# A two-layer graph kernel: ring slots by order of release, the last chunk whole, and the last two products interleaved

**Trace summary.** How to read it: one execution, slowest core, us unless ns; L and a number is a source line. 1 busy time by engine, 2 the same in 40 slices (tenths; PEclk the granted TensorE clock), 3 DMA queues, 4 the chain that set the end, 5 groups by cost and what they waited for, 6 DMA issues and landing times.

```text
span 799.9 us, 9057 instructions
## 1 busy us (share of the span) xinstructions
PE 756.0 (95%) x3346; PEld 614.4 (77%) x3346; DVE 551.9 (69%) x650; ACT 475.9 (60%) x1171; POOL 0.2 (0%) x4
## 2 busy tenths in 40 slices
PE   7998799999999897999999999999999999999994
PEld 5776687878778686878888888888888888877773
DVE  3775465747273543678666465988888889889994
ACT  5857474737171635414343245998988987576753
POOL 0000000000000000000000000000000000000000
PEclk8998999999999999999999999999999999999998
DMA  8929484645371906536545557999999999999860
GB/s 343 409 104 408 156 336 193 228 187 233 125 296 32 377 12 263 211 105 211 192 177 209 167 204 280 384 365 368 364 365 365 382 366 367 344 371 343 324 240 27
DMA packets 35531, 208.63 MB, mean 261 GB/s; under 512 B 3616, under 2 KB 8480, under 8 KB 11040
## 3 DMA queue, kind: packets, MB, share of 16 engines
q1 hardware_dynamic: 35200, 207.73, 68.1%
q10 hardware_dynamic: 288, 0.33, 0.1%
HBM read 205.95 MB, written 2.10 MB: 260 GB/s over the span
## 4 chain that ended last, share of the span: by engine, by line
PE 75%; DVE 11%; ACT 6%; DMA 6%; issue 2%; SPq 0%; ACTq 0%; DVEq 0%
PE accB L542 14%; PE accB L549 14%; PE accB L543 14%; PE accA L549 11%; PE accA L542 10%; PE accA L543 10%; DVE lo L343 6%; DMA raw<-in_adjT_b 5%; ACT hi L242 3%; ACT hi L247 2%; DVE rows L460 1%; ACT rows L283 1%; DVE stats L403 1%; PE nat L564 1%; PE nat L581 1%
## 5 line engine op out<-in xcount | busy, mean ns | idle before, releaser
L343 DVE TENSOR_TENSOR lo<-raw,hi 128x2048 fp32r<-128x2048 f32 x191 | 433.6, 2288 | 195.6 <-ACT hi L242 156.4
L242 ACT ACTIVATE hi<-raw 128x512 fp32r<-128x512 f32 x512 | 315.4, 620 | 128.3 <-DMA raw<-in_adjT_b 108.5
L542 PE MATMUL accA<-hi,x_hi 128*128 128x512 f32 x440 | 179.8, 409 | 22.6 <-ACT hi L242 22.6
L543 PE MATMUL accA<-hi,x_lo 128*128 128x512 f32 x440 | 176.8, 402 | 0.0
L247 ACT ACTIVATE hi<-raw 128x2048 fp32r<-128x2048 f32 x64 | 121.0, 1908 | 61.3 <-DMA raw<-in_adjT_b 61.3
L549 PE MATMUL accA<-lo,x_hi 128*128 128x512 f32 x440 | 122.7, 402 | 0.6 <-DVE lo L343 0.6
L542 PEld LDWEIGHTS accA<-hi,x_hi 128*128 128x128 f32 x440 | 85.3, 194 | 43.8 <-ACT hi L242 25.3
L542 PE MATMUL accB<-hi,v_hi 128*128 128x512 f32 x256 | 101.4, 396 | 0.8 <-DVE turned L399 0.8
L549 PEld LDWEIGHTS accA<-lo,x_hi 128*128 128x128 f32 x440 | 84.2, 193 | 22.7 <-DVE lo L343 4.2
L542 PE MATMUL accB<-hi,x_hi 128*128 128x512 f32 x256 | 100.9, 394 | 0.0
L543 PE MATMUL accB<-hi,v_lo 128*128 128x512 f32 x256 | 100.3, 392 | 0.0
(11 more groups left out here) (72 smaller groups left out, 366.1 us busy)
## 6 DMA issues: line engine op xcount, KB each, us to landing
raw<-in_adjT_b SPq DMA_DIRECT2D x127, 1024.0 KB, 5.9
raw<-in_adj_b SPq DMA_DIRECT2D x64, 1024.0 KB, 4.9
rows<-in_x_t SPq DMA_DIRECT2D x8, 256.0 KB, 10.1
rows<-in_xT_b SPq DMA_DIRECT2D x7, 256.0 KB, 11.9
out<-rows SPq DMA_DIRECT2D x7, 256.0 KB, 5.7
raw<-in_adjT_b SPq DMA_DIRECT2D x4, 256.0 KB, 5.7
rows<-in_xT_b ACTq DMA_DIRECT2D x1, 256.0 KB, 5.7
out<-rows SPq DMA_DIRECT2D x2, 128.0 KB, 1.8
```

Source lines behind the costliest of these rows:

```text
L242: last = nc.scalar.activation(hi[slot][:, t], raw[slot][:, t], ACT.Copy, accum_out=sums[:, TPB * K + t, C:C + 1])
L343: nc.vector.tensor_tensor(lo[slot][:], raw[slot][:], hi[slot][:], ALU.subtract).then_inc(s_lo, 1)
L542: nc.tensor.matmul(acc, r_hi[:, TPB * K + t], h[:, t], start=(first and t == 0), stop=False)
L543: nc.tensor.matmul(acc, r_lo[:, TPB * K + t], h[:, t], start=False, stop=False)
```

**Old kernel.**

- measured, median of 3: 801.25 us
- the profiled execution's own time: 801.91 us
- its span in the profile: 799.9 us
- TensorE matmul (PE) busy: 756.0 us, 95%
- TensorE weight load (PEld) busy: 614.4 us, 77%
- VectorE (DVE) busy: 551.9 us, 69%
- ScalarE (ACT) busy: 475.9 us, 60%
- moved by DMA: 208.63 MB, mean 261 GB/s
- mean granted TensorE clock: 0.976 of full
- chain that ended last: PE 75%, DVE 11%, ACT 6%, DMA 6%

**Computes.**

```python
def layer0(x):                       # U and Vt are both adj
    scale = sum(d_list * filt * d_list, axis=0)
    return adj @ (scale[:, None] * (adj @ (x @ weight))) + bias

def message(X, A, W):
    deg = sum(A, axis=1, keepdims=True)
    return (A / where(deg > 0, deg, 1.0)) @ X @ W

x = layernorm(x + layer0(x))
x = layernorm(x + message(x, adj, W_in) + message(x, adj.T, W_out))
```

**Change tried.** The order of loads in phases 1 and 2 stays. A load now takes the slot of the chunk that is released first: load n waits for n - 5 releases in all and takes the slot freed by release number n - 5; `slot_of` and `landed` are worked out from `rank` when the program is built. Phases 3 and 4 are one list: z2 for column blocks 0 to 3 with four accumulators, then z2 for column blocks 4 to 7 for the first four rows of blocks, then for each I from 0 to 3 y row I and a further row of z2, then y rows 4 to 7. Each z2 block's multiplication by W_out and each y row's by W_in are put at places of their own behind the last chunk. The last chunk is one product of twelve whole matmuls in place of two halves of twelve; what follows it is done in two halves, with the last tile scaled on VectorE and stored by itself. At the start the first block of x is loaded ahead of the first chunk, all by SyncE's queue, x W0 is issued two blocks ahead, and 18 warming matmuls replace 6. Cut diff:

```diff
-WARM = 6
+WARM = 18
...
-    ROWS4 = [3, 4, 2, 5, 1, 6, 0, 7]
+    HB = NB // 2
 
     phase1 = [((I + 1 + k) % NB, I) for I in range(NB) for k in range(NB)]
     phase2 = [(J, I) for I in range(NB - 2, -1, -1) for J in range(NB - 1, I, -1)]
-    phase3 = [(I, J) for J in range(NB) for I in range(NB - 1, -1, -1)]
-    phase4 = [(J, I) for I in ROWS4 for J in range(I + 1)]
+    z2_rows = [[("z2", I, J) for J in range(HB, NB)] for I in range(NB)]
+    y_rows = [[("y", J, I) for J in range(I + 1)] for I in range(NB)]
+    rest = [("z2", I, J) for I in range(NB - 1, -1, -1) for J in range(HB)] + sum(z2_rows[:HB], [])
+    for I in range(HB):
+        rest += y_rows[I] + z2_rows[HB + I]
+    rest += sum(y_rows[HB:], [])
     N1 = len(phase1)
     N2 = N1 + len(phase2)
-    N3 = N2 + len(phase3)
-    N4 = N3 + len(phase4)
-    chunks = phase1 + phase2 + phase3 + phase4
+    N4 = N2 + len(rest)
+    chunks = phase1 + phase2 + [c[1:] for c in rest]
+    is_z2 = [False] * N2 + [c[0] == "z2" for c in rest]
...
-    last4 = [n for n in range(N3, N4) if chunks[n][0] == chunks[n][1]]
+    last4 = [n for n in range(N2, N4) if not is_z2[n] and chunks[n][0] == chunks[n][1]]
+    last_z2 = [max(n for n in range(N2, N4) if is_z2[n] and chunks[n][1] == J) for J in range(NB)]
+    last_sum = [max(n for n in range(N2, N4) if is_z2[n] and chunks[n][0] // HB == k) for k in range(2)]
+
+    w_out_at = {last_z2[J] + 4 + (J - HB if J >= HB else 0): J for J in range(NB)}
+    w_in_at = {last4[I] + 3: I for I in range(NB - 1)}
+    assert not set(w_out_at) & set(w_in_at)
+    NAT_H, NAT_Y = {}, {}
+    for k, n in enumerate(sorted(list(w_out_at) + list(w_in_at))):
+        if n in w_out_at:
+            NAT_H[w_out_at[n]] = 3 * NB + k
+        else:
+            NAT_Y[w_in_at[n]] = 3 * NB + k
+    NAT_Y[NB - 1] = 5 * NB - 1
...
+    order = sorted(rank, key=rank.get)
+    slot_of, landed, landings = [], [], [0] * RING
+    for n in range(N4):
+        slot = n if n < RING else slot_of[order[n - RING]]
+        landings[slot] += 16 if n else 0
+        slot_of.append(slot)
+        landed.append(landings[slot])
...
-        acc4 = [accA[:, 0], accA[:, 1], accC[:, 0], accC[:, 1]]
+        z2_acc = [accC[:, 0], accC[:, 1], accB[:, 1], accB[:, 0]]
...
-                    sp.wait_ge(s_rel, rank[n - RING])
+                    sp.wait_ge(s_rel, n - RING + 1)
                 a, b = chunks[n]
-                src = adj_b if N2 <= n < N3 else adjT_b
-                sp.dma_start(raw[n % RING][:], src[a, b]).then_inc(s_raw[n % RING], 16)
-
-            def store(r, tiles):
-                I = ROWS4[r]
+                src = adj_b if is_z2[n] else adjT_b
+                sp.dma_start(raw[slot_of[n]][:], src[a, b]).then_inc(s_raw[slot_of[n]], 16)
+
+            def load_xT(n):
...
+            load_xT(0)
             J, I = chunks[0]
             for t in range(TPB):
                 sp.dma_start(raw[0][:, t], adjT_b[J, I, :, t]).then_inc(s_piece[t], 16)
+            load_xT(1)
             for n in range(1, N4):
-                if n < NB:
-                    b = chunks[n][0]
-                    sp.dma_start(rows[:, block_of(b)].rearrange("p t f -> p (t f)"), xT_b[b]).then_inc(s_xT[b], 16)
+                if n + 1 < NB:
+                    load_xT(n + 1)
...
+            sp.wait_ge(s_out, NB)
+            store(NB - 1, range(0, 2))
+            sp.wait_ge(s_out, NB + 1)
+            store(NB - 1, range(2, 3))
+            sp.wait_ge(s_fin, 1)
+            store(NB - 1, range(3, 4))
+            sp.wait_ge(s_st, 16 * (NB + 2))
...
+                act.wait_ge(s_rel, rank[last_z2[J]])
+                act.wait_ge(s_n, NAT_H[J] - 1)
+                nc.scalar.activation(turned[:, NAT_H[J] % 2], z2_acc[J % HB], ACT.Copy).then_inc(s_tz, 1)
...
+                if n + 1 in w_out_at:
+                    turn_h(w_out_at[n + 1])
                 for r in range(NB - 1):
+                    if n == last4[r] + 8:
+                        put_out(NB + r, r, range(TPB))
                     if n == last4[r] + 7:
-                        put_out(NB + r, r, range(TPB))
-                    if n == last4[r] + 6:
                         deviation(NB + r, slice(0, TPB))
-            act.wait_ge(s_rel, rank[N4 - 2])
-            act.wait_ge(s_ty, NB - 1)
-            nc.scalar.activation(part[:, NB - 2], acc4[(NB - 1) % 4], ACT.Copy).then_inc(s_lp, 1)
-            for h in range(2):
-                deviation(2 * NB - 1 + h, slice(2 * h, 2 * h + 2))
-                put_out(2 * NB - 1 + h, NB - 1, range(2 * h, 2 * h + 2))
+
+            act.wait_ge(s_rel, rank[N4 - 1])
+            act.wait_ge(s_n, NAT_Y[NB - 1] - 1)
+            for at in (slice(0, 2 * P), slice(2 * P, 4 * P)):
+                nc.scalar.activation(turned[:, 1, at], accA[:, 1, at], ACT.Copy).then_inc(s_lh, 1)
+            deviation(2 * NB - 1, slice(0, 2))
+            put_out(2 * NB - 1, NB - 1, range(0, 2))
+            deviation(2 * NB, slice(2, 4))
+            put_out(2 * NB, NB - 1, range(2, 3))
...
+                if n - 2 in w_out_at:
+                    h_block(w_out_at[n - 2])
+                for k in range(2):
+                    if n == last_sum[k] + 1:
+                        inverse(1, slice(HB * TPB * k, HB * TPB * (k + 1)))
                 for r in range(NB - 1):
+                    if n == last4[r] + 7:
+                        out_scale(NB + r, slice(0, TPB))
                     if n == last4[r] + 6:
-                        out_scale(NB + r, slice(0, TPB))
-                    if n == last4[r] + 5:
-                        out_block(NB + r, r, range(TPB), NAT_Y + r)
+                        out_block(NB + r, r, range(TPB), NAT_Y[r])
                     if n == last4[r] + 3:
                         y_sum(r)
             r = NB - 1
-            for h in range(2):
-                at = slice(HALF * h, HALF * h + HALF)
-                dve.wait_ge(s_lp, 1)
-                dve.wait_ge(s_h, h + 1)
-                dve.wait_ge(s_n, NAT_Y + r - 1)
-                nc.vector.tensor_tensor(turned[:, r % 2, at], accB[:, h, at], part[:, NB - 2, at],
-                                        ALU.add).then_inc(s_ty, 1)
-                if h == 1:
-                    out_block(NB + r, r, range(2), NAT_Y + r)
-                    out_scale(NB + r, slice(0, 2))
-            out_block(NB + r + 1, r, range(2, TPB), NAT_Y + r + 1)
-            out_scale(NB + r + 1, slice(2, TPB))
+            out_block(NB + r, r, range(0, 2), NAT_Y[r])
+            out_scale(NB + r, slice(0, 2))
+            out_block(NB + r + 1, r, range(2, 4), NAT_Y[r] + 1)
+            out_scale(NB + r + 1, slice(2, 4))
+            dve.wait_ge(s_rs, NB + 1)
+            row = TPB * NB - 1
+            k = (NB + r + 1) % 2
+            nc.vector.tensor_scalar(rows[:, row], rows[:, row], mv[:, k, 3, 0:1], rstd[:, k, 3:4],
+                                    ALU.subtract, ALU.mult).then_inc(s_fin, 1)
...
+                    if n < NB and t == 0:
+                        pe.wait_ge(s_xlo, n + 1)
                     nc.tensor.matmul(acc, r_lo[:, TPB * K + t], h[:, t], start=False, stop=False)
+                if n == 0:
+                    x_w0(1)
                 if n:
...
-                    if n + 1 < NB:
-                        x_w0(n + 1)
-                    pe.wait_ge(s_xlo, n + 1)
+                    pe.wait_ge(s_xhi, n + 1)
                 if n % NB == 0 and I >= 2:
                     pe.wait_ge(s_tz, I - 1)
                 mm = product(accA[:, I % 2], x_hi, x_lo, J, n, n % NB == 0, J == I)
+                if n + 2 < NB:
+                    x_w0(n + 2)
...
-            for n in range(N2, N3):
-                I, J = chunks[n]
-                pe.wait_ge(s_x1, NB - I)
-                if n % NB == N2 % NB:
-                    if J < 2:
-                        pe.wait_ge(s_os, 2 * NB - 1 - J)
-                    else:
-                        pe.wait_ge(s_tz, NB + J - 1)
-                product(accB[:, J % 2], x_hi, x_lo, I, n, I == NB - 1, I == 0).then_inc(s_rel, 1)
-                if n >= N2 + NB and (n - N2) % NB == 2:
-                    pe.wait_ge(s_tz, NB + J)
-                    by_rows(NAT_H + J - 1, J - 1, w_out, range(TPB))
-
-            r = 0
-            for n in range(N3, N4 - 1):
-                J, I = chunks[n]
-                if J == 0:
-                    if r < 2:
+            for n in range(N2, N4):
+                if is_z2[n]:
+                    I, J = chunks[n]
+                    pe.wait_ge(s_x1, NB - I)
+                    first = I == (NB - 1 if J < HB else 0)
+                    if first and J in (HB - 2, HB - 1):
+                        pe.wait_ge(s_os, NB + J + HB)
+                    elif first and J >= HB:
+                        pe.wait_ge(s_tz, NB + J - HB + 1)
+                    product(z2_acc[J % HB], x_hi, x_lo, I, n, first, n == last_z2[J]).then_inc(s_rel, 1)
+                else:
+                    J, I = chunks[n]
```

(156 more changed lines are left out.)

**Estimate beforehand.** The prediction took TensorE as the limit over the whole run. Phase 1 (25 us), y sums (2), the end (4) and the start (1) sum to 32 us off 801.25: 769 us, 8 times in 10 between 759 and 781.

**Effect.** Change in run time: -4.9%.

The changed kernel takes 761.44 us (median of 4 runs, 761.10 to 762.33) against 801.01 us for the kernel before on the same chip: ratio 0.9506, 95% interval 0.949 to 0.9523. That is 39.6 us less; 32 were forecast.

A forecast was written before the change was run, and what follows sets the result against it.

The forecast's parts named there:

- The mechanism: Phase 1 loads: all stop behind a diagonal chunk given back about four chunks late; taking the first released slot ends this.
- The term that was mis-sized: Phase 1: of 29.6 us lost to TensorE's waits for high parts and to the low clock, 25 us would be won.
- 22.6 of waits: Phase 1: TensorE waits for ScalarE's high parts, 22.6 us in eight waits.
- 7 of low clock: Slices from 60, 80 and 300 us: 187 matmuls took 46.9 us instead of 39.8, so 7 us lost.
- a discount: Phase 1: 25 of 29.6 us taken, as only five slots turn and early rows need all the DMA gave, 409 GB/s.
- The end: Last low part to last scaling, 13.4 us: twelve whole matmuls replacing 24 halves would save an estimated 4 us.
- The interleaving: VectorE's row work is spread, saving 2 of the 4.1 us that TensorE waits for y sums.
- The start: Start of the kernel: the changed start would give 1 us.
- The way to slower: Early waits are for DMA bandwidth and stay; VectorE stops TensorE 15 times, up to 1.6 us: about 815 us; slower 0.04.

**Why the prediction was right in kind and short in size.**

The forecast was 769 us, 32 us less; measured were 761.44 us, 39.6 less. The main cause of the gain was the one forecast, that loads no longer stop behind a slot which is given back late: with the slots by order of release alone the kernel before took 766.9 us, a ratio of 0.9588, 33 of the 39.6 us; and the whole change with the old slots took 794.63 us, a ratio of 0.9937.

**The mechanism.** The forecast said that a load, bound to slot n % 6, waits behind a diagonal chunk that is given back late, while other slots are free. The trace before shows one such stop: 16.1 us without a load, ended by the diagonal's second product, then six loads within 4.5 us, none of which had to wait; TensorE then stood for 4.8 us until the first of them could be used. With that product issued one chunk later the kernel before took 36.7 us more, and the changed kernel 761.49 us in place of 761.44 (one run each with that edit). So it is the stopped queue that costs, and neither the late product nor the DMA's rate.

**The term that was mis-sized.** For phase 1 the forecast took 25 us: 22.6 of waits and 7 of low clock, less a discount. The slots alone gave 33. The waits were right, the other two were not. Up to the first z2 matmul the kernel before and the one with the new slots alone make the same 2007 matmuls; the first takes 491.7 us, busy for 462.85, the second 456.84 us, busy for 450.65. So in these two traces 34.9 us are won, 22.7 of them waits and 12.2 matmuls that ran faster. First, then, the low clock cost 12 us and not 7: the forecast counted it only in the three slices that it looked at. In these it even took too much, since its 0.213 us a matmul came from a slice in which 8 of the 94 matmuls were short ones; at the 0.225 us that a matmul took over 280 us with the slots alone (1244 matmuls), their 187 matmuls lost 4.8 us, and some 7 us were lost elsewhere. Second, it took 4.6 us off, since five turning slots might not feed rows with one product a chunk. With the slots alone the waits for high parts were 0.2 us in the whole run: five slots were enough.

**The low clock comes from the gaps.** Between 60 and 200 us the granted clock was 0.93 with the old slots, 1.00 with the new ones, and 0.87 with the diagonal still later; the work of the whole run was the same in all three. The start has no part in it: with the new start and the old slots it was 0.94. The Trainium skill, in "TensorE: Matmul & The Clock Gate", Part 1, says that the clock has two levels, 1.2 and 2.4 GHz, that the lower one is the default, and that activity releases it. The traces agree: behind the 4.63 us wait that ended at 63.56 us in the kernel before, matmuls start 0.43 us apart, at the lower level, and from 69.3 us on 0.23 us apart again, at the upper one; with the new slots, where TensorE is busy for 140.00 us from 60 us on, the clock is 1.00. Not every gap had this price: all three waits of 4.6 to 4.8 us were followed by matmuls 0.43 us apart, but of the four of 1.9 to 2.3 us only two were (1.87 and 1.97 us, not 1.99 and 2.28).

**The end.** Forecast 4 us for one whole last product in place of two halves behind the low part; put into the kernel with the slots and the start it gave 3.9 us (ratio 0.9594 to 0.9545), uncertain by about 2 us. By that kernel's trace 10.2 us lie between the last low part and the last scaling, 3.1 less than before.

**The interleaving.** Forecast 2 of the 4.1 us that TensorE waits for y sums on VectorE; it gave 3.1 us (0.9545 to 0.9506), uncertain by about 2 us as well, and none of those waits is left. That this is because z2 chunks give VectorE room between the y rows was argued from its load and not tested apart.

**The start.** Forecast 1 us; the runs show none that they can tell from zero (0.9594 with it, 0.9588 without, uncertain by 2 and 1.5 us). With the new slots in both, the new start did away with 3.7 us that TensorE waited for x and brought 3.2 us of waits for ScalarE's high parts; the first z2 matmul came at 458.21 us with it and at 456.84 without. What limits those first chunks, the loads' landing or ScalarE, was not isolated.

**The way to slower** named in the forecast, early waits that stay and waits of 1.6 us at every y row and z2 block, did not come: behind 450 us TensorE waits for 1.1 us in all.

**What to carry to other kernels.**

Where buffers are released out of order, a ring that binds load n to slot n % k stops at the first buffer held; give the next load the slot that is released first, which costs nothing when the order is known at build time (here both kernels ran 9057 instructions). Look for it in the queue that issues the loads: a long wait on one release, then a burst of loads, and the engine that uses them standing idle. A long wait by itself is no sign of it. With the slots by order of release the queue still waits up to 15.0 us for one release between 40 and 340 us, while TensorE waits 0.2 us for high parts in the whole run:

```profile
SPq L202 <- PE accA L557: 105.9, 27, 15.0
```

When a stall is priced, add the low clock that follows it over the whole stage and not only in the worst slices.

**What the runs showed that was not expected.**

A gap can cost more than its length. In the trace of the kernel before with the diagonal one chunk later TensorE waits 30.1 us longer than in that of the kernel before (22.6 to 52.7), it is busy 4.2 us longer for as many matmuls (756.0 to 760.2), and the span is 34.2 us longer (799.9 to 834.1). A slice can also be fully busy at a low clock: the kernel before shows this right behind the gap that ended at 99.21 us.

```profile
100.00:120.00 20.00, 20.00 (x82) 16.23 (x81) 13.01 (x7) 15.00 (x48) 0.00 (x0) 0.92 0.84 336
```

TensorE is busy for all 20 us, and yet it issues 82 matmuls, where the slices from 60 to 300 us of the changed kernel, all at 1.00, hold 89 to 92. Single matmuls show the two speeds, here behind the gap that ended at 63.56 us:

```profile
66.28 0.63 PE L542 MATMUL accA<-hi,x_hi 128*128 128x512 f32 x1
66.71 0.63 PE L543 MATMUL accA<-hi,x_lo 128*128 128x512 f32 x1
...
69.26 0.39 PE L543 MATMUL accA<-hi,x_lo 128*128 128x512 f32 x1
69.49 0.39 PE L542 MATMUL accA<-hi,x_hi 128*128 128x512 f32 x1
```
